# A two-layer transformer on one core: causal attention's exit and the swiglu experts' entry by halves of the tokens

## What was changed

The exit and the entry are made for tokens 0 to 511 and 512 to 1023 apart. `C[0]`'s last products are flushed ahead of the last group's transposes, so the first half's context is whole when the last group's chunks begin. The first half's context copy (ACT), weights, sum and scaling (DVE), transposes and projection (PE) are put between the last group's chunk steps. The rest of both halves follows, each with its own residual add, squares, root, turn and copies; the router's matmuls wait for each half's `fm`. The join `x_lo` and the steps from the logits on stay whole. `exit_spread`, `exit_out` and `turn_half` write the context banks where the whole forms wrote `S[0]` and `R[0]`. Nine filler matmuls after the projection are gone. The root becomes two POOL instructions, and later waits on `normalised` and `x_turned` count one higher.

```diff
-POWERS = [(2, 0), (1, 0), (2, 1), (1, 2), (1, 0), (1, 0)]
-SWIGLU_POWER, SEARCH_POWER, GELU_POWER = 1, 3, 4
+POWERS = [(2, 0, 0, 8), (1, 0, 0, 4), (1, 0, 4, 8), (2, 1, 0, 8), (1, 2, 0, 8), (1, 0, 0, 8), (1, 0, 0, 8)]
...
                 transpose(late.pop(0))
+            if g == groups and a == 0 and causal:
+                steps += [("AV",) + t for t in waiting]
+                waiting.clear()
             due = todo[len(todo) * a // 4:len(todo) * (a + 1) // 4]
             if fix and len(due) > 1:
                 late.append(due.pop())
...
-            k, p = POWERS[n]
-            return nc.gpsimd.tensor_tensor(roots[:, 0:k], bases[:, 0:k], exponents[:, p:p + k], ALU.pow)
+            k, p, c0, c1 = POWERS[n]
+            return nc.gpsimd.tensor_tensor(roots[:, 0:k, c0:c1], bases[:, 0:k, c0:c1], exponents[:, p:p + k, c0:c1], ALU.pow)
...
                             ins = nc.tensor.transpose(R[k % 2][:, chunk(a)], probs[:, x % 2, a, chunk(j)], ident[:])
                         ins.then_inc(self.s("turned"), 1)
+                        if tail and x == self.groups - 1:
+                            tail(j)
...
+                    def exit_spread(x, j):
+                        pe.wait_ge(sem(f"{x}_recip"), j + 1)
+                        pe.wait_ge(sem(f"{x}_context"), 2 * j + 1)
+                        for i in range(4):
+                            ins = nc.tensor.transpose(C[j][0:D, chunk(i)], work[:, (4 * j + i) * D:(4 * j + i + 1) * D], ident[:])
+                        ins.then_inc(sem(f"{x}_spread"), 1)
+                    def exit_out(x, j, w, k):
+                        pe.wait_ge(sem(f"{x}_context"), 2 * j + 2)
+                        for i in range(4):
+                            ins = mm(C[j][:, i * D:(i + 1) * D], fm2[0:k, chunk(4 * j + i)], w, start=True, stop=True)
+                        ins.then_inc(sem(f"{x}_out"), 1)
+                    def turn_half(j, n):
+                        pe.wait_ge(sem("normalised"), n)
+                        for i in range(4):
+                            ins = nc.tensor.transpose(C[j][0:D, chunk(i)], xn[:, 4 * j + i, :], ident[:])
+                        ins.then_inc(sem("x_turned"), 1)
...
-                    AC.tensor(pe, scores_c, lambda x, j: v_pad[:, j, x // 2, :])
-                    normalise("C")
-                    pe.wait_ge(sem("C_context"), 2)
-                    by_token(R[0], fm2, wo_c[:], D, D, sem("C_out"))
-                    keep_busy(9)
-                    pe.wait_ge(sem("normalised"), 2)
-                    turn(xn, sem("x_turned"))
+                    def tail_c(j):
+                        if j == 3:
+                            exit_spread("C", 0)
+                        elif j == 5:
+                            exit_out("C", 0, wo_c[:], D)
+                    AC.tensor(pe, scores_c, lambda x, j: v_pad[:, j, x // 2, :], tail=tail_c)
+                    exit_spread("C", 1)
+                    exit_out("C", 1, wo_c[:], D)
+                    turn_half(0, 2)
                     keep_busy(4)
-                    pe.wait_ge(sem("M_fm"), 2)
-                    by_token(R[0], fm, router[:], D, E, sem("M_logits"))
+                    turn_half(1, 3)
+                    for j in range(2):
+                        pe.wait_ge(sem("M_fm"), 2 * j + 1)
+                        for c in range(4 * j, 4 * j + 4):
+                            ins = mm(R[0][:, c * E:(c + 1) * E], fm[0:D, chunk(c)], router[:], start=True, stop=True)
+                        ins.then_inc(sem("M_logits"), 1)
...
+                                if tail and x == att.groups - 1:
+                                    tail(j)
...
+                    def context_half(x, j):
+                        att = {"B": AB, "C": AC}[x]
+                        act.wait_ge(sem(f"{x}_products"), att.t_until(att.groups - 2 + j))
+                        copy(context_sum[:, half(j)], C[j][D:P, :]).then_inc(sem(f"{x}_ctx_copied"), 1)
...
-                    softmax_of(AC, lambda n: (n % NC + 1) * P, {3: round_queries_c})
-                    context("C")
-                    act.wait_ge(sem("x_turned"), 3)
-                    fn(fm[0:D, :], S[0][0:D, :], ACT.Identity, scale=affine[:, 3:4]).then_inc(sem("M_fm"), 1)
-                    fn(x_stack[0:D, :], S[0][0:D, :], ACT.Identity, scale=affine[:, 3:4]).then_inc(sem("M_fm"), 1)
+                    softmax_of(AC, lambda n: (n % NC + 1) * P, {3: round_queries_c}, lambda j: context_half("C", 0) if j == 1 else None)
+                    context_half("C", 1)
+                    for j in range(2):
+                        act.wait_ge(sem("x_turned"), 3 + j)
+                        for dst in (fm, x_stack):
+                            fn(dst[0:D, half(j)], C[j][0:D, :], ACT.Identity, scale=affine[:, 3:4]).then_inc(sem("M_fm"), 1)
...
+                    def exit_weights(x, j):
+                        att = {"B": AB, "C": AC}[x]
+                        dve.wait_ge(att.s("probs"), 4 * (att.groups - 1 + j))
+                        of_half = rsum[:].rearrange("p (h i) -> p h i", h=H)[:, :, 4 * j:4 * j + 4]
+                        step(v.reciprocal(of_half, of_half))
+                        by_chunk = rsum[:].rearrange("p (h i o) -> p i h o", h=H, o=1)[:, 4 * j:4 * j + 4]
+                        v.tensor_copy(work[:, 256 * j:256 * j + 256].rearrange("p (i h d) -> p i h d", i=4, h=H),
+                                      by_chunk.to_broadcast([P, 4, H, DH])).then_inc(sem(f"{x}_recip"), 1)
+                    def exit_sum(x, j):
+                        dve.wait_ge(sem(f"{x}_ctx_copied"), j + 1)
+                        v.tensor_tensor(context_sum[:, half(j)], C[j][0:D, :], context_sum[:, half(j)], ALU.add)\
+                            .then_inc(sem(f"{x}_context"), 1)
+                    def exit_scaled(x, j):
+                        dve.wait_ge(sem(f"{x}_spread"), j + 1)
+                        dve.wait_ge(sem(f"{x}_context"), 2 * j + 1)
+                        v.tensor_tensor(fm2[0:D, half(j)], context_sum[:, half(j)], C[j][0:D, :], ALU.mult)\
+                            .then_inc(sem(f"{x}_context"), 1)
...
+                            elif x == 4 * AC.groups - 2:
+                                exit_weights("C", 0)
                         elif kind == "T":
                             AC.take_lo(dve, x, j)
-                    normalise("C")
-                    dve.wait_ge(sem("C_out"), 1)
-                    step(v.tensor_tensor(toks(f_tok[:]), R[0][:], toks(f_tok[:]), ALU.add))
-                    squares_of(f_tok[:])
-                    power(root_base(0, 1e-6))
-                    scaled(xn[:], f_tok[:], roots[:, 0]).then_inc(sem("normalised"), 1)
-                    x_lo("M")
-                    dve.wait_ge(sem("M_logits"), 1)
+                            if x == AC.groups - 1:
+                                if j == 2:
+                                    exit_sum("C", 0)
+                                elif j == 4:
+                                    exit_weights("C", 1)
+                                    exit_scaled("C", 0)
+                    def into_swiglu(j):
+                        part = slice(4 * j, 4 * j + 4)
+                        dve.wait_ge(sem("C_out"), j + 1)
+                        step(v.tensor_tensor(f_tok[:, part], C[j][:, 0:256].rearrange("p (c d) -> p c d", d=D),
+                                             f_tok[:, part], ALU.add))
+                        step(v.tensor_tensor(sq[:, part], f_tok[:, part], f_tok[:, part], ALU.mult))
+                        step(v.tensor_reduce(total[:, part], sq[:, part], X, ALU.add))
+                        v.tensor_scalar(bases[:, 0, part], total[:, part], 1.0 / D, 1e-6, ALU.mult, ALU.add)\
+                            .then_inc(sem("power_base"), 1)
+                        n_powers[0] += 1
+                    def swiglu_normal(j):
+                        part = slice(4 * j, 4 * j + 4)
+                        dve.wait_ge(sem("powered"), SWIGLU_POWER + j)
+                        v.tensor_tensor(xn[:, part], f_tok[:, part], over_half(roots[:, 0, part]), ALU.mult)\
+                            .then_inc(sem("normalised"), 1)
+                    into_swiglu(0)
+                    exit_sum("C", 1)
+                    exit_scaled("C", 1)
+                    swiglu_normal(0)
+                    into_swiglu(1)
+                    swiglu_normal(1)
+                    x_lo("M", 4)
+                    dve.wait_ge(sem("M_logits"), 2)
```

More of the change, by code:

```diff
@@ L65 @@
 EXPONENTS = [-0.5, -0.5, 0.5]
-POWERS = [(2, 0), (1, 0), (2, 1), (1, 2), (1, 0), (1, 0)]
-SWIGLU_POWER, SEARCH_POWER, GELU_POWER = 1, 3, 4
+POWERS = [(2, 0, 0, 8), (1, 0, 0, 4), (1, 0, 4, 8), (2, 1, 0, 8), (1, 2, 0, 8), (1, 0, 0, 8), (1, 0, 0, 8)]
+SWIGLU_POWER, SEARCH_POWER, GELU_POWER = 2, 4, 5
 INPUTS = ["xT", "gateT", "projections", "columns", "attention_64", "attention_16", "positions", "experts_up",
@@ L86, in parts_of, with attend_steps @@
     return views
```

(26 more changed lines are left out.)

## The computation

```python
def _L0_ffn_ref(x, ln1_w, ln2_w, wq, wk, wv, wo, router_w, w1, w2, w3):
    ...
    scores = jnp.einsum('bhtd,bhsd->bhts', q, k) / jnp.sqrt(jnp.float32(HD))
    causal = jnp.tril(jnp.ones((Tx, Tx), dtype=bool))
    scores = jnp.where(causal[None, None], scores, jnp.float32(-1e+30))
    att = jax.nn.softmax(scores, axis=-1)
    y = jnp.einsum('bhts,bhsd->bhtd', att, v).transpose(0, 2, 1, 3).reshape(Bx, Tx, Cx)
    x = x + y @ wo.T
    flat = _rmsnorm(x, ln2_w).reshape(-1, Cx)
    probs = jax.nn.softmax(flat @ router_w.T, axis=-1)
    tp, ti = jax.lax.top_k(probs, TOPK)
    ...
    for e in range(NE):
        hh = jax.nn.silu(flat @ w1[e].T) * (flat @ w3[e].T)
        out = out + weights[:, e:e + 1] * (hh @ w2[e].T)
    return x + out.reshape(Bx, Tx, Cx)
```

## Where the time went without the edit

| | |
|---|---|
| median of 3 runs | 2204.25 us (2202.81 to 2205.99) |
| profiled execution, its own time | 2200.97 us |
| its span | 2199.2 us |
| PE / DVE / ACT / POOL busy | 76% / 71% / 53% / 22% |
| granted TensorE clock, mean | 0.84 |
| instructions | 22761 |

### Profiler output for the unedited kernel

One profiled execution on the slowest core, in us unless ns is written; L12 is line 12 of the kernel. 1 busy time (PEld: TensorE's weight loads), 2 busy tenths in 40 slices (PEclk: granted clock), 3 DMA queues, 4 the chain that ended last, 5 costly groups with the idle time before them and its releaser, 6 DMA issues. The chain is left out here.

```text
span 2199.2 us, 22761 instructions
## 1 busy us (share of the span) xinstructions
PE 1663.0 (76%) x7624; PEld 1200.0 (55%) x7624; DVE 1559.2 (71%) x2588; ACT 1172.8 (53%) x2042; POOL 489.8 (22%) x354
## 2 busy tenths in 40 slices
PE   4579877964869978884787988787387897877068
PEld 2368655633547856651555866564254785665044
DVE  5379676787468967769657977677756896766964
ACT  3147364475636627446563745555654572744646
POOL 5220001500640000421172000060145100023107
PEclk9779889886968979977887998997787798897578
DMA  7340200021042200003015020001103202001000
GB/s 279 100 101 11 87 1 6 20 82 44 6 103 56 80 15 1 5 20 115 10 33 125 12 89 1 6 20 58 68 0 88 74 12 85 1 0 58 0 11 5
DMA packets 33849, 103.59 MB, mean 47 GB/s; under 512 B 9114, under 2 KB 17628, under 8 KB 30253
## 3 DMA queue, kind: packets, MB, share of 16 engines
q1 hardware_dynamic: 32672, 99.07, 14.7%
q10 hardware_dynamic: 1053, 3.01, 0.4%
HBM read 67.27 MB, written 9.31 MB: 35 GB/s over the span
## 5 line engine op out<-in xcount | busy, mean ns | idle before, releaser
L829 DVE TENSOR_TENSOR probsT<-ring,probsT 128x512 fp32r<-128x512 f32 (+3 forms) x512 | 324.5, 638 | 117.1 <-ACT probsT L823 116.0
L823 ACT ACTIVATE probsT<-ring 128x512 fp32r<-128x512 f32 (+3 forms) x512 | 285.2, 557 | 208.1 <-PE ring L800 206.8
L800 PE MATMUL ring<-columns_sb,probs 128*128 128x128 f32 x1856 | 313.2, 291 | 81.0 <-ACT probs L1452 39.2
L943 POOL TENSOR_TENSOR probsT<-probs,probsT 128x512 fp32r<-128x512 f32 x224 | 291.0, 1299 | 185.1 <-ACT probsT L1293 168.3
L800 PEld LDWEIGHTS ring<-columns_sb,probs 128*128 128x128 f32 x1856 | 232.1, 149 | 168.1 <-DVE probsT L829 47.1
L1306 ACT ACTIVATE probs<-scores,nmax 128x1024 f32<-128x1024 f32 (+7 forms) x256 | 236.5, 924 | 69.2 <-DVE nmax L1533 69.2
L1533 DVE TENSOR_REDUCE nmax<-scores 128x1 f32<-128x1024 f32 (+7 forms) x256 | 252.4, 987 | 13.3 <-PE scores L1129 7.0
L501 POOL TENSOR_TENSOR st<-st,exponents 128x8 f32<-128x8 f32 (+1 forms) x24 | 49.5, 2062 | 844.2 <-DVE st L1527 686.4
L811 PE MATMUL context<-probsT,v_pad 128*128 128x512 f32 x448 | 202.8, 453 | 0.0
L1293 ACT ACTIVATE probsT<-probs 128x512 fp32r<-128x512 f32 x224 | 141.5, 632 | 88.8 <-PE context L1170 52.1
L814 PE MATMUL context<-probsT,v_pad 128*128 128x512 f32 x448 | 171.8, 384 | 0.7 <-DVE probsT L829 0.7
(11 more groups left out here) (373 smaller groups left out, 3630.5 us busy)
## 6 DMA issues: line engine op xcount, KB each, us to landing
region<-kept_m_hi SPq DMA_DIRECT2D x4, 2304.0 KB, 11.8
region<-kept_e_hi SPq DMA_DIRECT2D x4, 2048.0 KB, 9.3
region<-kept_m_lo SPq DMA_DIRECT2D x4, 1536.0 KB, 6.7
a_gate<-in_gateT SPq DMA_DIRECT2D x12, 512.0 KB, 3.5
halves<-in_gateT SPq DMA_DIRECT2D x12, 512.0 KB, 4.4
q_late<-q SPq DMA_DIRECT2D x16, 256.0 KB, 4.1
region<-kept_e_lo SPq DMA_DIRECT2D x4, 1024.0 KB, 4.8
region<-region SPq DMA_DIRECT2D x12, 256.0 KB, 4.5
```

Source lines behind the costliest of these rows:

```text
L800: ins = nc.tensor.transpose(R[k % 2][:, chunk(a)], probs[:, x % 2, a, chunk(j)], ident[:])
L823: nc.scalar.activation(probsT[:, 0, m % SPLIT, w:HALF], R[k % 2][:, w:HALF], ACT.Copy)\
L829: nc.vector.tensor_tensor(probsT[:, 1, m % SPLIT, w:HALF], R[k % 2][:, w:HALF], f(probsT[:, 0, m % SPLIT, w:HALF]), ALU.subtract).then_inc ...
L943: nc.gpsimd.tensor_tensor(probsT[:, 1, n % SPLIT, :], hidden[:, n % 3, :], f(probsT[:, 0, n % SPLIT, :]), ALU.subtract)\
```

## Expected

No engine full at the changed place; a chain from engine to engine bounds it. Removing 5.6 us behind the last product, which comes 4.9 us later, wins 0.7 us per sequence, 3 us in all: 2201.5 us, range 2194 to 2208.

## On the chip

New time over old: 1.0051, so slower.

| kernel | median | runs | ratio to before, 95% interval |
|---|---|---|---|
| before | 2202.81 us | 6 | |
| changed | 2213.62 us (2211.25 to 2214.68) | 6 | 1.0051 [1.0041, 1.0061] |

What follows compares the result with a forecast made beforehand.

Steps and rivals of the forecast that it cites:

- The chain has no full engine, and its last link is the logits' read: From last product (351.66 us) to logits' read (367.39), work passes engine to engine, none full; 15.7 us, passed four times.
- Behind the last product 15.7 us shrink to about 10.1: Exit after the last product: handling half the tokens leaves some 10.1 us with gaps, removing 5.6 us.
- The last group's steps grow by 4.9 us: Last group's chunk steps: first half's weights, sum, transposes, scaling and projection make the last product 4.9 us later.
- The gain at equal clock is 0.7 us per sequence: Whole changed place: 5.6 us removed, last product 4.9 us later; 0.7 us won per sequence, 3 us in all.
- The rival, a clock that falls in the last group and costs 2 us per sequence, 2209 us: Last group: waits lower PE's clock, stalls 2 us longer per sequence, 2209 us; slower by over 0.2% given 0.17.
- the list of what the change removes: Behind the last product: copy, sum, transposes, scaling, projection and later steps for half the tokens; 5.6 us removed.

## Afterwards

### Why the prediction was wrong

The forecast was 2201.5 us, no change worth speaking of; the measured time is 2213.62 us, 1.0051 times that of the kernel before [1.0041, 1.0061]. The main cause is TensorE's clock, and what brings it down is a line that the forecast never weighed: the change takes out nine filler matmuls behind the projection. With those nine left out of the kernel before, and nothing else changed, it took 2214.77 us (1.0060 [1.0041, 1.0079]). With nine fillers put back into the changed kernel, behind the last product, it took 2204.08 us (1.0005 [0.9996, 1.0015]). The missing fillers are not enough for the loss in every order, though: with TensorE's two new steps within the last group placed one and two chunks later, and still without the nine, the changed kernel took 2191.33 us (0.9957 [0.9945, 0.9968]).

- **The chain has no full engine, and its last link is the logits' read.** Right. The rows showed an engine at a time at work behind the last product, and that is also why a slower clock tells at once: the router's 16 matmuls went from 1.95 to 3.58 us with the logits' read waiting on them.
- **Behind the last product 15.7 us shrink to about 10.1.** Right in size where no long half-clock stretch comes: 10.55 us in the first sequence, 10.4 in all four with the nine fillers put back, and 10.65 with 16 fillers and the full clock up to the logits. In the changed kernel's other sequences it was 12.3 to 12.7 us, since the clock stood at half for 13.7 us from the exit into the gates. Those sequences also have another stretch at half in the experts' rounds, which lengthens the rounds by 1.1, 1.2 and 2.4 us; the forecast ended its sum at the logits and had nothing there.
- **The last group's steps grow by 4.9 us.** Right in kind, too small as measured. They grew by 5.3 to 5.4 us after the last row maximum and by 0.28 ahead of it (forecast: 0.5), 5.6 to 5.7 in all. TensorE, in order, waited 1.20 us for the first half's sum and 1.70 us for its scaling, and the chunks behind stood still. With the same work of TensorE placed one and two chunks later the last product ended at 12.6 us instead of 16.2 after the last row maximum. With fillers in those waits, and the clock full, it ended at 14.9: the other 1.2 to 1.3 us go with the 3.4 us at half clock that the changed kernel has there. At the full clock the steps grow by 4.4 us in all, so the forecast was then half a microsecond too high.
- **The gain at equal clock is 0.7 us per sequence.** Right at the logits, and partly by luck: with 16 fillers and the full clock up to there they come at 25.6 us after the last row maximum instead of 26.5, and that maximum 0.28 us later, so 0.7 us is won (the 3.4 us at half clock that the kernel before has in its exit lie over its fillers), from 5.1 won behind the last product (forecast: 5.6) less 4.4 lost ahead of its end (4.9). It does not reach the kernel's time: 3.4 us at half clock then fall into the experts' rounds, which take 1.1 to 1.3 us longer, and the kernel took 2203.67 us (1.0006 [0.9993, 1.0019]). With the nine fillers back, and 3.4 us at half clock left in the last group, the logits come at the same distance as before (26.4 to 26.6 us), and nothing is won there either: 2204.08 us against 2202.49.
- **The rival, a clock that falls in the last group and costs 2 us per sequence, 2209 us.** It named the right mechanism, mostly at the wrong place and too small. The last group lost 1.2 to 1.3 us to it; the long stretch came behind the last product and another in the rounds, and both were gone with the nine fillers put back. The three later sequences lost 3.0, 3.4 and 4.8 us, the first one 0.15.
- **The step that failed** is the list of what the change removes. The sum took every instruction at the clock of the rows read and had no term for the filler matmuls that go. They had cost nothing on the path, as they filled 3.9 us of a wait in which TensorE then stood for another 1.0 us. Leaving them out let the clock fall to half for 13.7 us in three sequences of four, and the path's instructions ran longer than their listed durations.

What stays open: why the first sequence keeps its clock. The record has half-clock stretches of 3.4 us there at the same place where the others have 13.7, with the instructions in the same order. Nor is it shown why the order with TensorE's later places gets by without the fillers: in three of its sequences 3.4 and 6.8 us at half are left, in the first one 17.1. Whether a stretch comes seems to turn on small shifts in time; the runs do not show which.

### What to carry to other kernels

Instructions that only keep TensorE at work are part of the schedule: before one is taken out, look at the granted clock of the stretch around it and at what stands on the path there, also some twenty microseconds later. Work that is woven into an in-order engine's steps should stand where its operand is already there; here two indices moved (fourth to fifth chunk, sixth to eighth) made the same weaving 0.9957 times the kernel before instead of 1.0051. When a chain of short steps is halved, what is won behind the join has to pay for what the woven half delays ahead of it: here 5.4 us won and 5.5 to 5.7 lost with the nine fillers back, and 4.9 won against 2.1 lost with TensorE's later places (in three sequences of four), although 4 us of that exit ran at half clock.

### What the runs showed of the hardware

- The clock fell to half for 13.7 us without any long wait: in the 18 us ahead of that stretch in the changed kernel's second sequence no gap between TensorE's matmuls was over 1.7 us. The Trainium skill ("TensorE: Matmul & The Clock Gate", on a second failure mode of the clock gate HAM) tells of a kernel whose clock goes up and down because TensorE idles briefly and often; this trace agrees, with seven gaps of 0.5 to 1.7 us in those 18 us.
- It need not come back when work does: in the 14 us from 890.53, same sequence, TensorE was busy for 13.29 at a mean clock of 0.52, about half of it in narrow matmuls (transposes, projection and router) and half in fillers and expert matmuls of 512 columns.
- A stretch at half clock may be moved rather than removed. With nine fillers behind the last product 3.4 us at half lay in the last group and none in the experts' rounds; with 16, seven of them in the last group's waits, none lay in the last group and 3.4 us in the rounds, in all four sequences. Their gain of 1 us at the logits was gone at the rounds' end.
- GpSimd's root took 1.01 us for 4 columns against 1.64 for 8, so halving it does not halve its time, and the two halves together take 0.4 us more.
